# A first projection pass over six key heads with partial sums put aside, a tile-by-tile second pass, and a last feed-forward chunk in two halves

## The chip, the cores and the metric

The kernel runs as one program on 8 cores of a Trainium2 chip, one batch element of 2048 tokens on each core, with no exchange between cores. The metric is the device time of one execution in microseconds (us), taken on the slowest core. On each core TensorE (PE) multiplies, VectorE (DVE), ScalarE (ACT) and GpSimd (POOL) do the elementwise work, and DMA instructions are issued from SyncE (SP), ScalarE and GpSimd. GpSimd's DMAs convert f32 to bf16 on the way.

## The reference

One post-norm transformer layer, cut to what matters (batch 8, sequence 2048, width 4096, 32 query heads and 8 key/value heads of 128):

```
q = x @ wq.T;  k = x @ wk.T;  v = x @ wv.T          # 32, 8, 8 heads
q, k = rope(q), rope(k)
probs = softmax(causal(q @ k.T / sqrt(128)))        # 4 query heads per key head
x = layernorm(x + (probs @ v) @ wo.T)
row_scale = clip(mean(abs(weight), axis=1), 1e-8)
out = (x @ sign(weight).T) * row_scale * scale_param   # limited to +-1e6
x = layernorm(x + out)
```

## The kernel before, in words

Everything is kept transposed: 4096 features in 32 slices of 128 partitions, tokens along the free dimension. The order of the work is written out by hand, engine by engine, and semaphores tie the engines together.

**Projection.** `TILES` lists 224 output tiles. A k or q tile is one head by 512 tokens and takes 32 matmuls of 512 columns, one for each slice c of x; a v tile is 128 tokens by 256 features and takes 32 matmuls of 256 columns. Tiles 0 to 31 are k, 32 to 95 v, 96 to 143 the first 12 q heads. `project(n, c0, c1)` (L340) issues the matmuls of tile n for the slices c0 to c1. x is loaded in two halves of 1024 tokens, each as 32 slices (`load_x`, L1029, 0.5 MiB of f32 each), on GpSimd's queue, where `load_x(k)` for k from 8 on waits until slice k-8 has landed. The key weights come as strips of one head, 2 MiB of f32 each (L1036 to L1051). While a half of x is arriving, PE goes slice by slice over eight tiles at once, one in each PSUM bank (tiles 0 to 7 over the first half, L367 to L372, and tiles 12 to 19 over the second, L377 to L382); tiles 8 to 11 (heads 4 and 5) stand between them and run with all their slices in a row. A bank is freed (`free_bank`, L321) by DVE's rotation of the tile that held it: `rope_sin` and `rope_cos` (L553 to L576), four or five instructions that end in a write to one of three `pesp` buffers, which SP stores to DRAM (`spill`, L870). DVE does not write a `pesp` buffer until its last store has landed.

**Feed-forward weights.** Beside the v and q tiles, 64 units of 1 MiB of the feed-forward weight are loaded by SP into two buffers; ACT takes their signs (L717), DVE their absolute sums (`sign_sums`, L578). Four units make one of 16 groups, and PE turns a group's sums into row sums with two small matmuls (`row_sums(p)`, L356), at the place in its tile order that `RS_AT` gives: 3 tiles behind the group's last unit.

**Attention.** 640 steps of two key blocks (`PAIRS`): scores on PE, exponentials on ACT, masks on POOL for the blocks on the diagonal, block sums on DVE, products on PE. `MM_TO` spreads the matmuls of the last 80 q tiles over the first 605 steps as filler, tile after tile. From step `FILL0` = 614 on, two matmuls of the output projection fill each of 28 steps. SP's queue, written in steps too, stores rotated q tiles (`SPILL_AT`) and attention outputs (`END_AT`, six steps behind), loads q tiles (L867), the attention output (L936, L941, L951) and the output weights `WO` (L947). WO lies where the second half of x lay, so it waits for the last projection tile.

**Output projection and first norm.** 128 tiles of 32 matmuls (`wo_part`). The residual is added by DVE, sums and squares are gathered by ACT and POOL. `statistics(j)` (L494) is two f32 matmuls that sum over the features; `inverse_std` on ACT and `variance` on DVE make mean and inverse deviation. `STAT_C` and `STAT_D` name the tile behind which each one is issued.

**Feed-forward and second norm.** 128 tiles in four chunks of 512 tokens; each tile is 32 matmuls of 512 columns with fp8 sign weights (L538), two tiles for each 1 MiB load of `SG`, three buffers. DVE scales and adds the residual (L684, L688), ACT squares, POOL adds both to the sums (L1134, L1137). A chunk is normalised while the next one is computed (L696, L698). The last chunk has none behind it, so it is normalised in a tail: DVE does 21 of its 32 tiles (L705, L707), POOL 11 (L1142, L1144), each in two instructions of 512 columns, and SP and ACT store them.

Of the kernel before, what the change touches and what calls it, by code (L numbers as in the profile page):

```python
# [19 lines left out]
IC = D // 128  # L20
# [58 lines left out]
for _p in range(16):  # L79
    RS_AT.setdefault(UPOS[4 * _p + 3] + 3, []).append(_p)  # L80
# [11 lines left out]
MM_TO = [min(NM, (NM * (p + 1)) // SPAN) for p in range(NP + 3)]  # L92
DONE_AT = {}
for _p in range(NP):
    for _k in range((MM_TO[_p - 1] if _p else 0) // IC, MM_TO[_p] // IC):
        DONE_AT.setdefault(_p, []).append(NTA + _k)

# [25 lines left out]
FILL0 = 614  # L123
# [7 lines left out]
STATS = [(0, (2, 3)), (1, (4, 5)), (0, (2, 3)), (0, (4, 5)), (1, (2, 3)), (0, (4, 5)), (0, (4, 5)), (0, (4, 5))]  # L131
STAT_C = {64: (0, 1)}
STAT_D = {0: (2,), 32: (3,), 64: (4, 5), 96: (6,)}
FIRST = (0, 1, 2, 4)
SECOND = (3, 5, 6, 7)
# [11 lines left out]
for _q in range(3):  # L147
# [3 lines left out]
TAIL_V = [o for o in range(32) if o % 3 != 1]  # L151


def build_nc():
# [40 lines left out]
    ld_sg = ring("ld_sg", 3)  # L195
# [7 lines left out]
    st_out = ring("st_out", NZ2)  # L203

    consts, proj_mm, rope_a, rope_b, rope_out = (sem("consts"), sem("proj_mm"), sem("rope_a"),
# [32 lines left out]
    with ExitStack() as mem:  # L238
# [7 lines left out]
        with ExitStack() as part:  # L246
            pa = part.enter_context
            WVB = [pa(nc.sbuf_tensor(f"wvb{j}", [128, IC * 256], BF16)) for j in range(2)]
            SGS = [pa(nc.sbuf_tensor(f"sgs{j}", [128, 2048], FP8)) for j in range(2)]
# [21 lines left out]
    with ExitStack() as mem:  # L271
# [7 lines left out]
        with ExitStack() as part:  # L279
            pa = part.enter_context  # L280
            SG = [pa(nc.sbuf_tensor(f"sgb{j}", [128, IC * 256], FP8)) for j in range(3)]
# [27 lines left out]
    def mean_of(j):  # L309
        return bank(STATS[j][1][0])  # L310

    def rstd_of(j):
        return bank(STATS[j][1][1])

    with nc.Block() as block:

        @block.tensor
        def _(te):
# [10 lines left out]
            def wait_strip(n):  # L329
# [3 lines left out]
                elif kind == "q":  # L333
                    te.wait_ge(ld_w[h % 2], 48 + 16 * (h // 2 + 1))
                elif h < 4:
                    te.wait_ge(ld_w[h], 32)
                else:
                    te.wait_ge(ld_w[h if h < 6 else h - 6], 16 if h < 6 else 48)

            def project(n, c0, c1):  # L340
                kind, h, st = TILES[n]
                slot = h if kind == "k" and h < 6 else h % 2
                for c in range(c0, c1):
# [5 lines left out]
                    else:  # L349
                        mm = te.matmul(bank(BANK[n]), strip(slot)[:, c * 128:(c + 1) * 128],  # L350
                                       XT[st // 2][:, c * 1024 + (st % 2) * 512:c * 1024 + (st % 2 + 1) * 512],
                                       start=(c == 0), stop=(c == IC - 1))
                if c1 == IC:
                    mm.then_inc(proj_mm, 1)

# [11 lines left out]
            for c in range(IC):  # L367
                te.wait_ge(ld_x[c % 8], 16 * (c // 8 + 1))
                for n in range(8):
                    if c % 16 == 0:  # L370
# [832 lines left out]
```

## Time and profile before

| what | value |
|---|---|
| device time, median of 3 runs | 3771.33 us (3765.96 to 4026.32) |
| profiled execution, its own device time | 3762.49 us |
| span of its slowest core (core 6) | 3760.7 us, other cores from 3745.9 |
| PE busy | 3636.8 us, 97% of the span |
| DVE, ACT, POOL busy | 1834.6, 1188.2, 1083.1 us |
| HBM read, written | 547.37 MB, 192.94 MB |

Start times are us from the first instruction of the core. A figure in square brackets at a row's end is the time that the engine stood idle before the row, and what it waited for. A matmul's own duration in a row overlaps the next one; the pace of a long run of them is its length divided by their number.

### The profile page before, as it was taken

Reading aid. Unit: us, or ns where it says so; the run is one execution under the profiler, and the core shown is the slowest. Engines: PE = TensorE matmul, PEld = TensorE weight load, DVE = VectorE, ACT = ScalarE, POOL = GpSimd, SP = SyncE. Lnnn points to the kernel's source line nnn. Section 1 sums busy time; section 2 is a strip of 40 time slices with the busy share of each in tenths; the row PEclk is TensorE's granted clock in tenths of the full one; section 3 lists DMA queues with packets and bytes.
Section 4 is the critical chain, followed back from the end, with each engine's and each line's share of the span. In section 5 each row is a group of like instructions: output and inputs, shape, how many; then the busy total and the mean of one; then the engine's idle time right before and its main releaser. Section 6 shows DMA issues by size and latency. Waiting matters only on the chain.

```text
span 3760.7 us, 58159 instructions; the slowest of 8 cores (3745.9 to 3760.7 us)
## 1 busy us (share of the span) xinstructions
PE 3636.8 (97%) x18144; PEld 1768.7 (47%) x18144; DVE 1834.6 (49%) x2807; ACT 1188.2 (32%) x1563; POOL 1083.1 (29%) x1098
## 2 busy tenths in 40 slices
PE   5999999999999999999999999999999999999995
PEld 2448864444444444444434444444444444444442
DVE  0354568866777767777641110232222246556344
ACT  0003332216777777777650000111111011211100
POOL 2100000002333333333233333333333333333334
PEclk9999999999999999999999999999999999999997
DMA  9757987754655555554346444677873357677444
GB/s 164 122 105 196 219 236 217 208 138 78 112 101 113 109 113 105 116 113 84 128 155 216 168 143 153 199 232 225 235 216 116 118 169 241 209 234 235 150 158 136
DMA packets 256844, 609.92 MB, mean 162 GB/s; under 512 B 43296, under 2 KB 96544, under 8 KB 230688
## 3 DMA queue, kind: packets, MB, share of 16 engines
q1 hardware_dynamic: 178928, 410.34, 36.3%
q0 software_dynamic: 25344, 100.67, 17.4%
q10 hardware_dynamic: 52272, 95.18, 7.3%
q8 instruction: 154, 2.52, 0.3%
q14 instruction: 146, 1.20, 0.1%
HBM read 547.37 MB, written 192.94 MB: 197 GB/s over the span
## 4 chain that ended last, share of the span: by engine, by line
PE 92%; DMA 4%; DVE 1%; POOL 1%; issue 1%; ACT 0%; SPq 0%; POOLq 0%; DVEq 0%; ACTq 0%
PE ps_p L350 17%; PE ps_s L538 12%; PE ps_p L538 12%; PE ps_s L459 12%; PE ps_p L459 12%; PE ps_s L350 7%; PE ps_s L345 2%; DMA xtb<-xt 2%; PE ps_s L412 2%; PE ps_s L413 2%; PE ps_pv L439 2%; PE ps_pv L441 2%; PE ps_pv L350 2%; PE ps_den L350 2%; DMA str<-wf_s 2%; PE ps_pv L434 1%
## 5 line engine op out<-in xcount | busy, mean ns | idle before, releaser
L350 PE MATMUL ps_p<-xtb,str 128*128 128x512 bf16 x2880 | 729.3, 380 | 0.0
L764 ACT ACTIVATE pr<-ps_s 128x1024 bf16<-128x1024 f32 x384 | 391.8, 1021 | 183.7 <-PE ps_s L413 159.3
L538 PE MATMUL ps_p<-yb,sgb 128*128 128x512 bf16 x2048 | 447.9, 379 | 0.0
L538 PE MATMUL ps_s<-yb,sgb 128*128 128x512 bf16 x2048 | 447.2, 379 | 0.0
L350 PEld LDWEIGHTS ps_p<-xtb,str 128*128 128x128 bf16 x2880 | 277.3, 98 | 307.5 <-issue 3.2
L1134 POOL TENSOR_TENSOR s<-s,z 128x512 f32<-128x512 f32 x124 | 157.7, 1272 | 558.5 <-DVE z L688 558.5
L1077 POOL TENSOR_SCALAR_AFFINE_SELECT pr<-pr 128x512 bf16<-128x512 bf16 x256 | 172.2, 673 | 503.4 <-ACT pr L760 503.1
L538 PEld LDWEIGHTS ps_p<-yb,sgb 128*128 128x128 fp8e4 x2048 | 200.5, 98 | 242.9 <-issue 2.3
L538 PEld LDWEIGHTS ps_s<-yb,sgb 128*128 128x128 fp8e4 x2048 | 200.3, 98 | 241.7
L1117 POOL TENSOR_TENSOR s<-s,zt 128x512 f32<-128x512 f32 x124 | 157.5, 1270 | 538.8 <-DVE zt L670 538.8
L808 ACT ACTIVATE sq<-zt 128x512 f32<-128x512 f32 x128 | 80.7, 631 | 726.5 <-DVE zt L670 724.4
L350 PE MATMUL ps_s<-xtb,str 128*128 128x512 bf16 x1152 | 258.1, 381 | 39.3 <-DMA xtb<-xt 39.3
L826 ACT ACTIVATE sq<-z 128x512 f32<-128x512 f32 x128 | 80.6, 630 | 629.4 <-DVE z L688 629.4
L760 ACT ACTIVATE pr<-ps_s 128x1024 bf16<-128x1024 f32 (+1 forms) x256 | 202.5, 805 | 146.8 <-PE ps_s L409 124.2
L459 PE MATMUL ps_p<-yb,wob 128*128 128x512 bf16 x1024 | 228.2, 379 | 0.0
L670 DVE TENSOR_TENSOR zt<-ps_p,zt 128x512 f32<-128x512 f32 x64 | 44.3, 692 | 372.8 <-PE ps_p L459 288.3
L459 PE MATMUL ps_p<-b,wob 128*128 128x512 bf16 x1024 | 223.8, 379 | 0.0
L1087 POOL TENSOR_TENSOR at<-pvs,rec 128x512 bf16<-128x512 f32 x128 | 166.2, 1298 | 199.6 <-ACT rec L750 199.6
L459 PE MATMUL ps_s<-yb,wob 128*128 128x512 bf16 x1024 | 223.6, 379 | 0.0
L459 PE MATMUL ps_s<-b,wob 128*128 128x512 bf16 x1024 | 223.6, 379 | 0.0
L634 DVE TENSOR_TENSOR t<-pr 128x512 bf16<-128x512 bf16 (+1 forms) x320 | 141.3, 442 | 123.4 <-ACT pr L764 76.4
L670 DVE TENSOR_TENSOR zt<-ps_s,zt 128x512 f32<-128x512 f32 x64 | 44.3, 692 | 317.5 <-PE ps_s L459 313.9
(140 smaller groups left out, 5155.1 us busy)
## 6 DMA issues: line engine op xcount, KB each, us to landing
wob<-wo_scr SPq DMA_DIRECT2D x32, 2048.0 KB, 9.5
sgb<-sg_scr SPq DMA_DIRECT2D x64, 1024.0 KB, 7.0
wvb<-wf_s SPq DMA_DIRECT2D x40, 1024.0 KB, 7.3
str<-wq_s POOLq DMA_DIRECT2D x32, 1024.0 KB, 10.5
wo_scr<-wo_s POOLq DMA_DIRECT2D x64, 512.0 KB, 8.1
zt<-xt SPq DMA_DIRECT2D x128, 256.0 KB, 7.0
z_scr<-zt ACTq DMA_DIRECT2D x128, 256.0 KB, 5.3
zl<-z_scr SPq DMA_DIRECT2D x128, 256.0 KB, 7.1
```

The source lines that it names most:

```text
L350: mm = te.matmul(bank(BANK[n]), strip(slot)[:, c * 128:(c + 1) * 128], XT[st // 2][:, c * 1024 + (st % 2) * 512:c * 1024 + (st % 2 + 1) * ...
L459: mm = te.matmul(bank(RING[t % 4]), WO[k % 2][:, c * 256 + (o % 2) * 128:c * 256 + (o % 2) * 128 + 128], x_half(t)[:, c * 1024 + ch * 512: ...
L538: mm = te.matmul(bank(RING[t % 4]), SG[(t // 2) % 3][:, c * 256 + (o % 2) * 128:c * 256 + (o % 2) * 128 + 128], Y[:, (q % 2) * 16384 + c * ...
L634: ve.tensor_add(T1[:, c0:512], first, second).then_inc(padd, 1)
L670: ve.tensor_add(ZT[t % 4][:], bank(RING[t % 4]), ZT[t % 4][:]).then_inc(z_out, 1)
L760: sc.activation(pr[:].rearrange("p (b s) -> p b s", b=2)[:, :, c0:512], ps[:].rearrange("p (b s) -> p b s", b=2)[:, :, c0:512], AF.Exp, sc ...
L764: sc.activation(pr[:], ps[:], AF.Exp, scale=ISCALE).then_inc(exp_out, 1)
L808: sc.activation(SQ[t % 2][:], ZT[t % 4][:], AF.Square).then_inc(sq_out, 1)
L1077: gp.affine_select(view, view, pattern=[[-128, 2], [1, 256]], compare_op=ALU.is_ge, fill=0.0, base=0, channel_multiplier=-1).then_inc(sel_ ...
L1087: gp.tensor_tensor(AT[g % 3][:], PVS[g % 2][:], REC[g % 2][:], op=ALU.mult).then_inc(at_out, 1)
L1117: gp.tensor_tensor(s1, s1, ZT[t % 4][:], op=ALU.add).then_inc(acc_a, 1)
L1134: gp.tensor_tensor(s1, s1, z2[:], op=ALU.add).then_inc(acc2_a, 1)
```

## The change

Six things change; what is computed stays the same.

1. First half of x: `TILES` now begins with heads 4, 5, 2, 3, and heads 0 and 1 come as tiles 8 to 11. Over the slices 0 to 15 PE works on heads 0, 1, 2, 3 with eight tiles at once. The four partial sums of heads 0 and 1 are copied by DVE from PSUM to a buffer `PART`. Heads 4 and 5 take their banks and catch up on slices 0 to 15, then heads 4, 5, 2, 3 go over the slices 16 to 31, and last heads 0 and 1 do slices 16 to 31; DVE adds `PART` to them before their rotation. The key weights are loaded in pieces of 4, 12, 16 or 8 slices, in the order of use. SP loads the rotation tables when slice 16 of x has landed (before: slice 8). The last two slices of the first half are done tile by tile.
2. Second half of x: the slices 0 to 11 are done tile by tile (tiles 12 to 19), 12 to 27 slice by slice, 28 to 31 tile by tile.
3. `RS_AT`: row sums of groups 0 to 6 stand 7 tiles behind their unit, not 3.
4. Attention: the two last q tiles run in halves, so that the first half of that x buffer is free 32 matmuls before the end (`x_free`); WO is loaded then, at step 598, and `FILL0` is 607. SP's spills and stores come two steps later in its order, and its first three q loads two tiles earlier.
5. `STAT_C`: the statistics of the first norm are issued in the middle of the next tile.
6. The last feed-forward chunk is two halves of 256 tokens, 32 tiles each (`FT`, 160 tiles in all), with statistics of their own; its second half takes the weights in falling order and keeps the four pairs that are in the buffers. `SG` has four buffers. The tail normalises only the last 256 tokens.

```
-for _h in (0, 1, 2, 3):
+for _h in (4, 5, 2, 3):
     TILES += [("k", _h, 0), ("k", _h, 1)]
-for _h in (4, 5):
+for _h in (0, 1):
     TILES += [("k", _h, 0), ("k", _h, 1)]
...
-    RS_AT.setdefault(UPOS[4 * _p + 3] + 3, []).append(_p)
+    RS_AT.setdefault(UPOS[4 * _p + 3] + (7 if _p < 7 else 3), []).append(_p)
...
+MM = [(NTA + m // IC, m % IC) for m in range(NM - 2 * IC)]
+for _c in (0, 16):
+    for _n in (NT - 2, NT - 1):
+        MM += [(_n, _c + k) for k in range(16)]
...
-FILL0 = 614
+FILL0 = 607
...
+FT = [(q, o, 0, 512) for q in range(3) for o in range(32)]
+FT += [(3, o, 0, 256) for o in range(32)]
+FT += [(3, 2 * (15 - i) + k, 256, 256) for i in range(16) for k in range(2)]
...
-STAT_D = {0: (2,), 32: (3,), 64: (4, 5), 96: (6,)}
+STAT_D = {0: (2,), 32: (3,), 64: (4, 5), 96: (6,), 128: (7,)}
...
-            for c in range(IC):
+            for c in range(16):
                 te.wait_ge(ld_x[c % 8], 16 * (c // 8 + 1))
+                if c in (0, 4):
+                    te.wait_ge(ld_w[c // 4], 64)
+                for k in range(8):
+                    mm = te.matmul(bank(k), strip(k // 2)[:, c * 128:(c + 1) * 128],
...
+            for n in range(4):
+                te.wait_ge(part_out, n + 1)
+                project(n, 0, 16)
+            for c in range(16, IC - 2):
...
+            for n in range(8):
+                project(n, IC - 2, IC)
+
             for n in range(8, 12):
                 wait_strip(n)
                 free_bank(n)
-                project(n, 0, IC)
-            for c in range(IC):
+                project(n, 16, IC)
+
+            for n in range(12, 20):
+                free_bank(n)
+                for c in range(12):
+                    if n == 12:
+                        te.wait_ge(ld_x[c % 8], 16 * (4 + c // 8 + 1))
+                    project(n, c, c + 1)
+            for c in range(12, IC - 4):
...
+                if 8 <= n < 12:
+                    k = n - 8
+                    ve.tensor_tensor(ps, ps, PART[:, k * 512:(k + 1) * 512], op=ALU.add).then_inc(part_out, 1)
...
-            for p in range(NP + 8):
-                if p in SPILL_AT:
-                    spill(SPILL_AT[p])
-                if p - 6 in END_AT:
-                    g = END_AT[p - 6]
+            for p in range(NP + 9):
+                if p - 2 in SPILL_AT:
+                    spill(SPILL_AT[p - 2])
+                if p - 8 in END_AT:
+                    g = END_AT[p - 8]
...
-                if p == SPAN + 1:
-                    sy.wait_ge(proj_mm, NT)
+                if p == XFREE_STEP + 1:
+                    sy.wait_ge(x_free, 1)
```

**GpSimd's queue at the start.** Names: `str` and `wvb` hold the key strips of two heads each, `xtb` holds x. Before:

```order
L1037 DMA str<-wk_s 128x2048 x2
L1037 DMA wvb<-wk_s 128x2048 x2
L1033 DMA xtb<-xt 128x1024 x8
L1042 DMA str<-wk_s 128x2048 x2
L1042 DMA wvb<-wk_s 128x2048 x2
L1033 DMA xtb<-xt 128x1024 x24
L1046 DMA wvb<-wk_s 128x4096 x2
L1033 DMA xtb<-xt 128x1024 x32
```

And in the changed kernel:

```order
L1135 DMA str<-wk_s 128x512 x2
L1135 DMA wvb<-wk_s 128x512 x2
L1130 DMA xtb<-xt 128x1024 x4
L1135 DMA str<-wk_s 128x1536 x2
L1135 DMA wvb<-wk_s 128x1536 x2
L1130 DMA xtb<-xt 128x1024 x12
L1135 DMA wvb<-wk_s 128x2048 x2
L1135 DMA wvb<-wk_s 128x1024 x4
L1130 DMA xtb<-xt 128x1024 x8
L1135 DMA wvb<-wk_s 128x1024 x4
L1130 DMA xtb<-xt 128x1024 x8
L1135 DMA str<-wk_s 128x2048 x2
```

The first slice of x stands behind 1 MiB of weights and no longer behind 4 MiB; the sum up to the second half of x (12 MiB of weights, 16 MiB of x) is the same, in 20 weight loads where there were 10.

**PE where the first half of x ends.** `ps_s`, `ps_pv`, `ps_den` and `ps_p` are PSUM, eight banks in all, four of them `ps_s`. Before:

```order
L350 MATMUL ps_p<-xtb,wvb 128x512 x2
L350 MATMUL ps_s<-xtb,wvb 128x512 x128
L350 MATMUL ps_pv<-xtb,str 128x512
L350 MATMUL ps_den<-xtb,str 128x512
L350 MATMUL ps_p<-xtb,str 128x512 x2
L350 MATMUL ps_s<-xtb,wvb 128x512 x4
```

And in the changed kernel:

```order
L392 MATMUL ps_p<-xtb,wvb 128x512 x4
L392 MATMUL ps_s<-xtb,str 128x512 x64
L392 MATMUL ps_pv<-xtb,str 128x512 x12
L392 MATMUL ps_den<-xtb,str 128x512 x12
L392 MATMUL ps_p<-xtb,str 128x512 x24
L392 MATMUL ps_s<-xtb,wvb 128x512 x48
```

Tiles 8 to 11 shrink from 128 matmuls to 64, since half of their sum was put aside; behind them each of the tiles 12 to 19 does 12 slices in a row before the round over eight banks begins.

**SP near the end of attention.** `qt` are q tiles on their way in (`qt2`, `qt0`, `qt1` here those of steps 606, 612 and 620), `at` attention outputs, `pesp` rotated q tiles, `wob` the output weights. Before:

```order
L867 DMA qt2<-q_scr 128x512
L867 DMA qt0<-q_scr 128x512
L924 DMA at_scr<-at2 128x512
L867 DMA qt1<-q_scr 128x512
L947 DMA wob0<-wo_scr 128x8192
L947 DMA wob1<-wo_scr 128x8192
```

And in the changed kernel:

```order
L1042 DMA wob0<-wo_scr 128x8192
L1042 DMA wob1<-wo_scr 128x8192
L1019 DMA at_scr<-at1 128x512
L962 DMA qt2<-q_scr 128x512
L962 DMA qt0<-q_scr 128x512
L962 DMA qt1<-q_scr 128x512
```

The two loads of 2 MiB now stand ahead of three q loads instead of behind them.

## Rows read from the trace of the kernel before

**Rows 1.** PE's waits, whole span: us in total, times, longest.

```profile
PE ps_s L350 <- DMA xtb<-xt: 39.3, 7, 21.6
PE ps_p L362 <- DVE absp L592: 8.8, 1, 8.8
PE ps_s L412 <- DMA qt<-q_scr: 4.9, 1, 4.9
PE ps_pv L512 <- POOL s L1137: 4.7, 1, 4.7
```

**Rows 2.** Timeline of PE, 0 to 300 us: start, length, work, idle before.

```profile
49.91 1.86 PE L350 MATMUL ps_s<-xtb,str 128*128 128x512 bf16 x4 [12.16 <-DMA xtb<-xt]
...
104.58 29.43 PE L350 MATMUL ps_s<-xtb,wvb 128*128 128x512 bf16 x128 [4.59 <-DMA wvb<-wk_s]
...
138.76 0.58 PE L350 MATMUL ps_s<-xtb,wvb 128*128 128x512 bf16 x1 [2.71 <-DVE pesp L576]
...
196.08 7.07 PE L350 MATMUL ps_pv<-xtb,wvb 128*128 128x512 bf16 x32 [1.80 <-DVE pesp L576]
```

**Rows 3.** Chain of waits in order of time: full-pace runs of matmuls.

```profile
223.87 27.63 PE ps_s L350 x128
...
300.08 13.97 PE ps_s L345 x128
...
3696.76 13.83 PE ps_s L538 x64
```

**Rows 4.** Timeline of POOL, its DMA issues at the start.

```profile
8.89 0.53 POOL L1042 DMA_DIRECT2D str<-wk_s  x1 [0.81 <-DMA str<-wk_s]
...
20.14 0.53 POOL L1042 DMA_DIRECT2D wvb<-wk_s  x1 [3.36 <-DMA wvb<-wk_s]
...
35.41 0.53 POOL L1033 DMA_DIRECT2D xtb<-xt  x1 [1.26 <-DMA xtb<-xt]
...
114.25 0.53 POOL L1033 DMA_DIRECT2D xtb<-xt  x1 [15.64 <-DMA xtb<-xt]
...
131.02 0.53 POOL L1033 DMA_DIRECT2D xtb<-xt  x1 [0.89 <-DMA xtb<-xt]
```

**Rows 5.** Timeline of DVE: first and last of the twelve rotations of tiles 0 to 11.

```profile
98.58 0.69 DVE L559 TENSOR_TENSOR tmp<-ps_s,sinb 64x512 f32<-64x512 f32 x1 [97.24 <-PE ps_s L350]
...
137.93 0.69 DVE L576 TENSOR_TENSOR pesp<-tmp,ps_s 128x512 bf16<-128x512 f32 x1
```

**Rows 6.** Timeline of POOL: the load of the fourth v strip.

```profile
392.54 0.53 POOL L1054 DMA_DIRECT2D wvb<-wv_s  x1 [56.09 <-PE ps_pv L345]
```

**Rows 7.** Groups by form: one 256-column and one 512-column addition of DVE.

```profile
L592 DVE TENSOR_TENSOR absp<-absp,red 128x256 f32<-128x256 f32 x48 | 20.4, 425 | 5.0
...
L705 DVE TENSOR_TENSOR z<-z,ps_pv 128x512 f32<-128x512 f32 x21 | 14.3, 681 | 1.6 <-ACT ps_den L788 1.6
```

**Rows 8.** Timeline of all engines in the tail.

```profile
3715.32 1.56 PE L512 MATMUL ps_pv<-s,oned 128*128 128x512 f32 x2 [4.75 <-POOL s L1137]
3716.68 1.91 PE L514 MATMUL ps_den<-s,oned 128*128 128x512 f32 x2
...
3721.74 0.69 DVE L705 TENSOR_TENSOR z<-z,ps_pv 128x512 f32<-128x512 f32 x1 [1.61 <-ACT ps_den L788]
...
3750.33 0.69 DVE L707 TENSOR_TENSOR z<-z,ps_den 128x512 f32<-128x512 f32 x1
```

**Rows 9.** Stretches: length, busy us of each engine, granted clock, DMA share, GB/s.

```profile
300.00:400.00 100.00, 100.00 (x920) 89.75 (x919) 52.60 (x26) 35.79 (x43) 1.06 (x2) 1.00 0.86 213
...
1889.00:1903.00 14.00, 8.75 (x41) 3.15 (x40) 9.47 (x17) 11.74 (x16) 6.47 (x7) 1.00 0.69 264
...
3400.00:3700.00 300.00, 300.00 (x1388) 136.00 (x1386) 135.87 (x201) 37.57 (x60) 107.32 (x88) 1.00 0.53 169
```

**Rows 10.** Line L947, the WO loads: us from issue to landing.

```profile
DMA to landing us min/median/max: 7.9/10.4/12.9
```

**Rows 11.** DMA issues, 3400 to 3700 us: count, KB each, median us to landing.

```profile
zt<-z_scr SPq DMA_DIRECT2D x44, 256.0 KB, 7.4
```

More of the change, by code:

```diff
@@ L146 @@
 NORM_AT = {}
-for _q in range(3):
+for _q in range(4):
     for _o in range(32):
@@ L248, in build_nc @@
             WVB = [pa(nc.sbuf_tensor(f"wvb{j}", [128, IC * 256], BF16)) for j in range(2)]
+            with ExitStack() as early:
+                PART = early.enter_context(nc.sbuf_tensor("part", [128, 2048], F32))
             SGS = [pa(nc.sbuf_tensor(f"sgs{j}", [128, 2048], FP8)) for j in range(2)]
@@ L280, in build_nc @@
             pa = part.enter_context
[L281 removed]
+            SG = [pa(nc.sbuf_tensor(f"sgb{j}", [128, IC * 256], FP8)) for j in range(4)]
         al(nc.sbuf_tensor("hold_wo", [128, 2 * IC * 256], BF16))
@@ L309, in mean_of, with z2_part, sum_columns @@
     def mean_of(j):
-        return bank(STATS[j][1][0])
+        return bank(STATS[j][2][0])[:, 0:STATS[j][1]]
     def rstd_of(j):
-        return bank(STATS[j][1][1])
+        return bank(STATS[j][2][1])[:, 0:STATS[j][1]]
+    def z2_part(part, o):
+        q, c0, w = PARTS[part]
+        return Z2[(32 * q + o) % NZ2][:, c0:c0 + w]
+    def sum_columns(t):
+        q, o, c0, w = FT[t]
+        return S1[:, c0:c0 + w], S2[:, c0:c0 + w]
     with nc.Block() as block:
@@ L525, in _ @@
                     te.wait_ge(ld_b[3], 64)
-                wo_part(t, NFILL if t < 2 else 0, IC)
-                for j in STAT_C.get(t, ()):
-                    statistics(j)
-            for t in range(128):
-                q, o = t // 32, t % 32
+                if t - 1 in STAT_C:
+                    wo_part(t, 0, 16)
+                    for j in STAT_C[t - 1]:
+                        statistics(j)
+                    wo_part(t, 16, IC)
+                else:
+                    wo_part(t, NFILL if t < 2 else 0, IC)
+            for t, (q, o, c0, w) in enumerate(FT):
                 if t >= 4:
@@ L544, in _ @@
                     statistics(j)
-            statistics(7)
+            statistics(8)
         @block.vector
@@ L592, in sign_sums @@
                     ve.tensor_add(ABSP[p % 2][:], ABSP[p % 2][:], RED[:]).then_inc(abs_out, 1)
+            for k in range(4):
+                ve.wait_ge(part_mm, k + 1)
+                ve.tensor_copy(PART[:, k * 512:(k + 1) * 512], bank(k)).then_inc(part_out, 1)
             ve.wait_ge(ld_cos, 32)
@@ L997, in _ @@
                         sy.dma_start(out=SG[k][:], in_=d_sg[k]).then_inc(ld_sg[k], 16)
-            for t in range(128):
-                q, o = t // 32, t % 32
+            for t, (q, o, c0, w) in enumerate(FT):
                 if t < 4:
```

250 lines of the change are left out of this document (149 added, 101 removed).

## The prediction

> **What bounds the kernel now.** I read the waits of PE first, then its timeline over the first 300 us, GpSimd's load queue and DVE's rotations beside it, then the tail. PE is busy 97% of the span and runs at full pace for most of it. Of its waits over the whole span four are long enough to matter [rows 1]: 39.3 us for slices of x, 8.8 for the row sums of one weight group, 4.9 for a q tile in attention, 4.7 for the last statistics. Full pace is 27.63/128 = 0.216 us for 512 columns, 13.97/128 = 0.109 for 256 [rows 3]. So whatever is gained must come out of three places where PE stands or is done.
>
> *The first pass.* Tile 20 starts at 196.1 us [rows 2]. The 20 tiles ahead of it are 640 matmuls, 138.1 us. So 58 us are lost there: 21.6 before the first matmul, 12.2 before slice 8, 4.6 for heads 4 and 5, the rest for single slices, banks and restarts. A gap costs more than its length: behind the gap of 4.59 us a run of 128 matmuls took 29.43 us instead of 27.63 [rows 2, 3], the clock being back at 1.2 GHz for a while, so 1.8 us on top. The loads have no gap. Weight loads of 1 MiB land 3.75 us apart (8.89 to 20.14, three of them), slices of 0.5 MiB 1.97 apart (slice 0 at 21.6, slice 7 at 35.4), and from slice 0 to slice 32 (114.2) 26 MiB pass in 92.6 us: 3.56 us for 1 MiB [rows 1, 4].
>
> *The row sums.* One wait of 8.8 us. GpSimd puts a v strip of 4 MiB into the same engines at 392.5 [rows 6], and the unit loads stand behind it.
>
> *The tail.* The last matmul ends at 3696.76 + 13.83 = 3710.6 [rows 3], the span at 3760.7: 50.1 us. They are 11.1 to the first normalisation on DVE (3721.7), 29.3 for its 21 tiles (to 3751.0), 9.7 for the last store and the end [rows 8].
>
> **First pass, new.** The volume up to slice 32 is the same (28 MiB and 2 of tables), so slice 32 still lands at about 114. What changes is what PE can do until then. I carry the 3.56 us through the new queue. Slice 0 stands behind 3 MiB less: 21.6 - 3 x 3.75 = 10.4. Slice 3: 15.7; slice 4, behind 3 MiB of weights: 28.2; slice 15: 47.7; heads 4 and 5: 54.9; slice 16: 63.8; slice 23, with the tables beside it: 83.4; slice 24: 92.3; slice 31: 104.8; heads 0 and 1: 111.9. PE does a slice in 8 x 0.216 = 1.73 and loses 1.6 to 1.8 at each restart. It ends slice 15 at 50.6, heads 4 and 5 (64 matmuls, 13.8) at 70.4, slice 23 at 85.1, slice 31 at 108.3, heads 0 and 1 (again 13.8) at 127.3. Then tile 12 follows its slices and ends with slice 11 of that half (slice 43), which lands at 131.0 [rows 4]. Seven tiles of twelve matmuls take 18.1: 149.3.
>
> Here DVE is the other limit. Its twelve rotations took 98.6 to 138.6, 40.0 us [rows 5]. They now start at 105.2 and carry four additions of 512 columns (0.68 each [rows 7], 0.8 with the gap): the twelfth ends at 148.4, and only then tile 19 has its bank. With that and a restart I put the end of the 12-slice runs at 151.8. Sixteen slices of eight matmuls (27.6) and eight runs of four (6.9) follow; all slices are there by then. Tile 20 starts at 186.3, and its wait of 1.8 for a bank is gone, since the tiles now end 0.86 us apart and the first one's rotation is 6 us ahead. **-9.8 us.** The four copies to PART (0.7 each) lie in the wait for heads 4 and 5. Bounds: with no restart and banks in time, 111.9 + 13.8 + 55.3 = 181.0, so -15; if the rotations wait longer for their stores, nothing. On ten more loads: twice a slice less a weight load, 2 x 1.97 - 3.75, leaves 0.2 us a load that does not go with the bytes, 2 us in all, the bound on the losing side.
>
> The Trainium skill (DMA: Bandwidth & Descriptors, Bandwidth) advises DMAs of 1 MiB or more and gives each a fixed part of about 2 us. Ten more loads would by that be an estimated 20 us; the 0.2 above speaks against it as long as loads overlap.
>
> **Row sums.** Four tiles later is 4 x 3.49 = 14 us for a wait of 8.8. **-8.8.** What is late next: the groups behind it get the same 14 us, groups 7 on none, while PE comes 8.8 earlier. No wait shows there in the rows, which says only that they are not late now. Bounds 0 and -8.8. I take the whole, as the v strip's load has passed by then.
>
> **Last chunk and tail.** The 256 columns of DVE take 0.425 us, the 512 take 0.681 [rows 7]. The tail's 42 instructions save 0.26 each: **-11.0**. The chain of 11.1 ahead of it (two on DVE, two on POOL, two pairs of matmuls, four on ACT and DVE) I scale by the same 0.62: **-4.2**; bounds 0 and -5.5. POOL's 11 tiles are taken to shrink alike, with half the columns; if they kept their whole length, the 11.0 would be lost, which is the bound on that side. On the other side: 64 tiles of 3.49 are 223.5, 32 of 6.92 were 221.3: **+2.2**. The statistics at tile 96 wait for POOL's sums, which come 4.75 us after the tile before ended [rows 8]; tile 96 now covers only 3.49: **+1.3**. The statistics added at tile 128 are half of 3.4 us (3715.32 to 3718.7 [rows 8]): **+1.7**; their sums are of 256 columns and in time. Behind these waits stand only the next tiles on PE; DVE runs up to three tiles behind before a bank is missed, and that is 10 us. Sum of this part -10.0.
>
> **Attention and its end.** Before, steps 605 to 613 and the last one have no filler, and PE stands 14.0 - 8.75 = 5.3 us of them [rows 9]. Now steps 605, 606 and 635 to 642 have none: again ten. The same filler is moved, not added, and the exposed steps now end the stage. WO's two loads take 12.9 us from issue to landing [rows 10] and now precede the q tile of step 606; from step 598 there are eight steps of up to 8.2 matmuls, 1.78 us, some 13 us. That tile may come 0 to 2 us late. The 4.9 us for a q tile [rows 1] stay: around the 7 MiB load ahead of it SP's order is unchanged. The last two q tiles share their banks sooner, 16 matmuls (3.8 steps) behind the tile before: a bank up to 1 us late. SP's later stores have two steps of slack. I take **0**, bounds -5.3 and +6.5. The statistics in the middle of a tile move work with no wait now: 0.
>
> **Sum.** -9.8 - 8.8 - 11.0 - 4.2 + 2.2 + 1.3 + 1.7 + 0 = -28.6. From the profiled execution's 3762.5 that is 3733.9. The runs shown have their median at 3771.3 and their lowest at 3766.0, 8.8 and 3.5 us above it, as executions of one kernel differ; the middle of these three figures is 3766.6, and from it the sum gives **3738**.
>
> **Rivals.**
> *A, the rotations eat the first pass.* If the pesp stores land later beside denser loads and each rotation takes 4.2 us instead of 3.3, the twelfth ends 10 us later (158) and tile 19 and all behind it with it. For it: PE waited 2.71 us for a rotation at 138.8 [rows 2]. Against: the loads are as dense now. 3748.
> *B, slower: the last chunk is bound by its DMAs.* Two half tiles last 6.98 us and need 1 MiB of weights, 0.25 of z and, while chunk 2 is stored, 0.5 of stores: 1.83 MB, 263 GB/s; from tile 128 on 1.57 MB, 225 GB/s. From 263 GB/s on this decides. If the engines gave only the 213 GB/s of 300 to 400 us [rows 9], the pairs would take 8.6 and 7.4: 16 x 1.6 + 14 x 0.4 = 31 us: 3769, slower than before by 3. Against: 169 GB/s at a share of 0.53 is 319 at full share [rows 9]. z tiles land in 7.4 us [rows 11] and are due in about 7.5, which DVE's slack covers.
> *C, the row-sum wait moves* to a later group and keeps its 8.8: 3747.
> *D, each extra load costs its fixed part* of 2 us on the shared queue, and PE's matmuls all come 20 us later in the first pass: 3758; the distances of 1.97 and 3.75 [rows 1, 4] make it unlikely.
> *E, the end of attention gains* its 5.3 us and the first pass 3 more: 3730.
>
> **How the numbers follow.** Forecast 0.60, A 0.15, B 0.07, C 0.08, D 0.04, E 0.06. The range: the forecast's own terms spread it over 3728 to 3748 (first pass -15 to 0, attention -5 to +6, rarely together); with A, C, E and most of D it is 3722 to 3757, and B and the far ends, under 2 in 10, stay out. A measurement of this kernel tells about 2% (75 us) from no change. That would take more than all 50 us of the tail and half of the first pass; B's bounds do not reach it the other way. So within 2%: 0.96, 0.02 on either side.
>
> **What would show it.** Right: first matmul near 10 us, tile 20 near 186, no wait of PE for row sums, last matmul to end 34 to 36 us, a wait of about 1.3 before the statistics at tile 96, tiles of the last chunk at 3.49. Wrong: slice 32 later than 118 (D), the twelfth rotation after 155 (A), gaps of PE for SG or a DMA share near 1.0 in the last 224 us before the tail (B), a new wait for row sums (C).

## The result

| | before | changed |
|---|---|---|
| median of the runs beside each other | 3814.61 us (22 runs, 3762.53 to 4397.21) | 3747.49 us (22 runs, 3744.22 to 4442.92) |
| ratio, 95% interval | 1 | 0.9955 [0.9937, 0.9973] |
| profiled execution, span of its slowest core | 3762.49, 3760.7 (core 6) | 3745.57, 3743.9 (core 3) |

Executions in which all cores of one die, or of both, run at a lower clock are in both medians and not in the ratio. By the ratio the change is worth 0.3 to 0.6%, 10 to 24 us; between the two profiled executions it is 16.9 us. The forecast was 28.6 us of gain and 3738; measured is about 60% of that gain. The time lies inside the stated range of 3722 to 3757, but the size of the gain was wrong, and three terms made it so.

PE's waits over the whole span of the slowest core, to be held against [rows 1]:

```profile
PE ps_s L416 <- DMA xtb<-xt: 22.1, 2, 13.9
PE ps_s L485 <- DMA qt<-q_scr: 11.7, 2, 8.8
PE ps_s L392 <- DMA xtb<-xt: 9.0, 4, 6.5
PE ps_pv L392 <- DMA xtb<-xt: 7.4, 5, 2.1
PE ps_pv L589 <- POOL s L1241: 4.4, 2, 3.1
```

The wait for row sums is gone. The waits for x are 38.5 us in all, as before (39.3), but lie elsewhere. The wait for q tiles in attention has grown from 4.9 to 11.7 us and is now two waits. The statistics cost 4.4 us in two places, where it was 4.7 in one.

PE's timeline at the start (start, length, work, idle before), against [rows 2]:

```profile
13.90 1.44 PE L416 MATMUL ps_s<-xtb,str 128*128 128x512 bf16 x3 [13.90 <-DMA xtb<-xt]
...
135.92 0.59 PE L392 MATMUL ps_pv<-xtb,str 128*128 128x512 bf16 x1 [1.99 <-DMA xtb<-xt]
137.15 0.58 PE L392 MATMUL ps_pv<-xtb,str 128*128 128x512 bf16 x1 [0.64 <-DMA xtb<-xt]
137.53 5.17 PE L392 MATMUL ps_den<-xtb,str 128*128 128x512 bf16 x12
...
192.61 7.07 PE L392 MATMUL ps_pv<-xtb,wvb 128*128 128x512 bf16 x32
```

and GpSimd's queue beside it, against [rows 4]. Each load of a slice is issued when the slice eight places ahead has landed, so these two rows date the landings of slices 32 and 43:

```profile
115.52 0.53 POOL L1130 DMA_DIRECT2D xtb<-xt  x1 [7.34 <-DMA xtb<-xt]
...
137.54 0.53 POOL L1130 DMA_DIRECT2D xtb<-xt  x1 [0.70 <-DMA xtb<-xt]
```

PE starts 3.5 us later than the 10.4 forecast. Tile 12 follows its slices one by one (the two waits at 136 and 137) and ends with slice 43. From that landing to tile 20 PE has no wait: 55.1 us. The matmuls alone would take 52.7 of them at 0.216 us each. The rest went with the clock: behind the waits of tile 12 the twelve matmuls of tile 13 took 5.17 us, 0.43 each, and the granted clock from 134 to 140 us was 0.50, its level of 1.2 GHz. Tile 20 starts at 192.6, forecast 186.3.

The last chunk and the tail, against [rows 8]:

```profile
3486.88 1.10 PE L589 MATMUL ps_pv<-s,oned 128*128 128x512 f32 x2 [1.25 <-POOL s L1241]
...
3712.91 1.19 PE L589 MATMUL ps_pv<-s,oned 128*128 128x256 f32 x2 [3.13 <-POOL s L1241]
...
3717.20 0.42 DVE L792 TENSOR_TENSOR z<-z,ps_pv 128x256 f32<-128x256 f32 x1 [1.18 <-ACT ps_den L876]
3717.72 0.42 DVE L794 TENSOR_TENSOR z<-z,ps_den 128x256 f32<-128x256 f32 x1
...
3718.58 0.42 DVE L794 TENSOR_TENSOR z<-z,ps_den 128x256 f32<-128x256 f32 x1
```

A normalised tile now takes DVE 0.86 us (3717.72 to 3718.58), 18 us for 21 of them, where it took 29.3. The wait at tile 96 is 1.25 us, forecast 1.3.

The slowest core alone misleads here, and the most useful table is one by stage over all cores. It is worked out from each core's timeline in the two profiled executions: the start of the first v tile, the length of the stretch to attention, of attention, of the output projection to the first feed-forward tile, of the four chunks, and of the tail.

| us | first v tile | to attention | attention | to feed-forward | chunks | tail | span |
|---|---|---|---|---|---|---|---|
| before, core 6 | 279.0 | 575.2 | 1088.0 | 875.6 | 892.4 | 50.5 | 3760.7 |
| changed, core 3 | 275.5 | 564.4 | 1095.3 | 876.9 | 897.4 | 34.4 | 3743.9 |
| difference | -3.5 | -10.8 | +7.3 | +1.3 | +5.0 | -16.1 | -16.8 |
| before, mean of 8 | 275.3 | 568.2 | 1090.8 | 875.7 | 893.0 | 50.7 | 3753.7 |
| changed, mean of 8 | 271.9 | 564.6 | 1093.0 | 876.4 | 897.5 | 34.3 | 3737.5 |
| difference | -3.5 | -3.6 | +2.1 | +0.7 | +4.5 | -16.4 | -16.1 |
| forecast | -9.8 | -8.8 | 0 | 0 | +5.2 | -15.2 | -28.6 |

The right half of the forecast is right to 1.3 us; the 0.7 us that the stretch to the feed-forward part grew in the mean show as no wait of PE, and their cause is open. The left half is where the gain went missing. Core 6, from which every row of the prediction was read, had the latest first v tile of all eight, the longest stretch to attention (564.4 to 575.2 over the cores; 564.4 is the length without a wait for row sums) and the shortest attention.

### The profile page after: what moved, and what is told of

It is laid out like the page before. It is cut to its first block, busy times and chain, and to the rows that moved or that the text cites. A ratio compares the mean times of both kernels' runs of the same rounds, so it can differ in the third digit from the quotient of the medians.

```text
span 3743.9 us, 61188 instructions; the slowest of 8 cores (3730.8 to 3743.9 us)
## 1 busy us (share of the span) xinstructions
PE 3643.7 (97%) x19172; PEld 1870.5 (50%) x19172; DVE 1864.7 (50%) x2944; ACT 1193.3 (32%) x1598; POOL 1087.5 (29%) x1172
## 3 DMA queue, kind: packets, MB, share of 16 engines
q14 instruction: 152, 1.25, 0.1%
## 4 chain that ended last, share of the span: by engine, by line
PE 93%; DMA 4%; DVE 1%; issue 1%; POOL 0%; ACT 0%; SPq 0%; DVEq 0%; ACTq 0%; POOLq 0%
PE ps_p L392 16%; PE ps_s L619 12%; PE ps_s L532 12%; PE ps_p L619 12%; PE ps_p L532 12%; PE ps_s L392 7%; PE ps_s L387 3%; DMA xtb<-xt 3%; PE ps_s L485 2%; PE ps_s L486 2%; PE ps_pv L512 2%; PE ps_pv L514 2%; PE ps_den L392 2%; PE ps_pv L392 2%; PE ps_s L480 1%; PE ps_pv L507 1%
## 5 line engine op out<-in xcount | busy, mean ns | idle before, releaser
L619 PE MATMUL ps_p<-yb,sgb 128*128 128x512 bf16 (+1 forms) x2560 | 450.7, 336 | 0.0
L619 PE MATMUL ps_s<-yb,sgb 128*128 128x512 bf16 (+1 forms) x2560 | 449.8, 336 | 0.0
L619 PEld LDWEIGHTS ps_p<-yb,sgb 128*128 128x128 fp8e4 x2560 | 250.7, 98 | 194.5 <-issue 2.3
L619 PEld LDWEIGHTS ps_s<-yb,sgb 128*128 128x128 fp8e4 x2560 | 250.3, 98 | 193.0
L1238 POOL TENSOR_TENSOR s<-s,z 128x512 f32<-128x512 f32 (+1 forms) x155 | 163.3, 1053 | 551.4 <-DVE z L777 551.4
L921 ACT ACTIVATE sq<-z 128x512 f32<-128x512 f32 (+1 forms) x160 | 87.1, 545 | 623.6 <-DVE z L777 589.0
L392 PE MATMUL ps_s<-xtb,str 128*128 128x512 bf16 x1088 | 237.3, 379 | 1.4 <-DMA str<-wk_s 1.4
```

What stands on the lines that cost most here:

```text
L619: mm = te.matmul(bank(RING[t % 4])[:, 0:w], SG[SG_SLOT[m]][:, c * 256 + (o % 2) * 128:c * 256 + (o % 2) * 128 + 128], Y[:, (q % 2) * 16384 ...
L1238: gp.tensor_tensor(s1, s1, z2, op=ALU.add).then_inc(acc2_a, 1)
```

## The experiments

Twelve runs follow, in four groups (the first four of the table below "changed", the next four, y_attn with wo_y, and old_first with new_first), each group on one chip and beside the kernel before. The kernel before was not profiled again beside them; its row is from the first execution. The columns are the ratio to the kernel before with its interval, and means over the cores of the profiled execution in us: landing of slice 43, start of the first v tile, stretch to attention, attention. A star marks runs in which two cores are left out of the means; the last finding below is about them.

| run | ratio | slice 43 | first v | to attention | attention |
|---|---|---|---|---|---|
| before | 1 | 131.0 | 275.3 | 568.2 | 1090.8 |
| changed | 0.9955 [0.9937, 0.9973] | 134.6 | 271.9 | 564.6 | 1093.0 |
| after_again | 0.9936 [0.9913, 0.9958] | 132.8 | 270.2 | 565.7 | 1095.0 |
| row_back | 0.9963 [0.9943, 0.9983] | 133.1 | 270.2 | 573.8 | 1093.2 |
| attn_back | 0.9932 [0.991, 0.9953] | 132.4 | 270.0 | 564.5 | 1092.6 |
| pieces | 0.9951 [0.9925, 0.9978] | 133.6 | 270.7 | 564.7 | 1093.7 |
| first_only* | 1.002 [1.0, 1.004] | 131.7 | 268.7 | 568.2 | 1090.7 |
| row_only | 1.0003 [0.9985, 1.0021] | 132.1 | 276.4 | 564.4 | 1091.0 |
| w8* | 0.9972 [0.9958, 0.9986] | 130.3 | 272.5 | 566.6 | 1093.3 |
| y_split | 0.9933 [0.9913, 0.9952] | 129.9 | 267.1 | 564.4 | 1084.4 |
| y_attn* | 0.9912 [0.988, 0.9945] | 130.2 | 267.4 | 564.4 | 1082.0 |
| wo_y* | 0.9908 [0.9874, 0.9942] | 129.8 | 267.2 | 564.5 | 1081.1 |
| old_first | 0.9929 [0.9916, 0.9941] | 130.9 | 275.1 | 564.4 | 1081.4 |
| new_first* | 0.9929 [0.9916, 0.9943] | 129.4 | 266.3 | 564.5 | 1081.2 |

### The changed kernel once more

**after_again**, no edit.

> The changed kernel once more, as the measure for the three runs beside it. If its gain of some 17 to 21 us is made of stages as the two traces say (means over the eight cores: -3.5 up to the first v tile, -3.6 from there to attention, +2.1 in attention, +4.5 in the feed-forward part, -16.4 in the tail), each of these comes again within 2 us and the ratio is 0.993 to 0.997. If the stages were chance of one execution, they come out differently by 5 us or more.

Every stage came again within 2 us, and the ratio is 0.9936. On this chip the first v tile started at 270.2 and slice 43 landed at 132.8, 1.7 and 1.8 us earlier than in the first execution. Loads differ by one or two us between executions and chips, so a difference of that size needs a partner on the same chip.

### Row sums

**row_back**, all row sums at their old distance:

```diff
-    RS_AT.setdefault(UPOS[4 * _p + 3] + (7 if _p < 7 else 3), []).append(_p)
+    RS_AT.setdefault(UPOS[4 * _p + 3] + 3, []).append(_p)
```

> The changed kernel with all row sums 3 tiles behind their unit, as before. Theory 1 (mine, a read of one core): the wait of 8.8 us is the kernel's, so the slowest core gets 8.8 us longer. Theory 2: the wait is one core's, at other cores 0 to 4 us; the mean from the first v tile to attention grows by 3 to 4 us, from 564.6 to 568, and the slowest core by whatever its own wait is, 0 to 9. Rival 3: with the first pass as it is now no core waits there, and nothing changes.

The stretch to attention grew by 8.1 us in the mean (573.8 for 565.7), with waits on every core, from 1.8 to 13.3 us in sum. That is the shape of theory 2, a wait of another length on each core, at twice its size. On the slowest core (7):

```profile
PE ps_p L406 <- DVE absp L677: 9.6, 3, 6.2
```

**row_only**, the opposite edit alone on the kernel before.

> The kernel before with the row sums four tiles later for the first seven groups, and nothing else. Theory 1, the wait for row sums is there on every core but of different length (first v tile to start of attention was 564.4 to 575.2 us before, mean 568.2, and is 564.4 without a wait): that stretch falls to 564.4 to 565 on all cores, 3 to 4 us in the mean and 5 to 8 on the slowest core, the whole by -3 to -8. Theory 2, the wait moves to a later group when the first pass is the old one: the stretch stays over 567 in the mean.

The stretch is 564.4 us on all eight cores, 3.8 under the mean of before, as theory 1 said, but the time is not told from that of before (1.0003, where theory 1 had 3 to 8 us off). So the shift was worth 4 us here and 8 in row_back. It is tempting to put the difference down to the new first pass, which brings PE earlier while the sums stay. The run first_only, below, speaks against that: it has the new first pass with the old distance and needs 568.2 us for the stretch, no more than the kernel before. The loads of the chip or of the execution are left as the likelier cause, and no run here settles it. My term of 8.8 was the largest wait of the eight cores of before, not what the change removes from the time.

### The first pass

**first_only**, the first pass and its loads alone on the kernel before (parts 1 and 2 of the change).

> The kernel before with the new first pass alone (six key heads over the first 16 slices, four partial sums put aside and added back, tiles 12 to 19 tile by tile over their first 12 slices, the new order of loads); row sums, attention and last chunk as before. Theory 1, the term of the prediction was read from one core and is worth what all cores show: the first v tile starts 3 to 5 us earlier in the mean (near 271 for 275.3), and the row sums, three tiles behind their last unit as before, make PE wait 6 to 13 us in the mean, since PE comes earlier and the units do not: the start of attention moves by 0 to 1 us, the whole by less than 2. Theory 2, the first pass is worth its 10 us and something else of the change took it back: first v tile near 265, start of attention 8 to 10 us earlier, the whole near -9.

The six cores start the first v tile at 268.7, 7.7 us ahead of row_only on the same chip, and need 568.2 to attention, with waits for row sums of 0.6 to 5.3 us. That is between the two theories: more than 3 to 5 us at the v tile, less than 6 to 13 us of waits behind it. The time did not fall (1.002), for the reason under old_first.

**pieces**, the eight loads of 256 KiB for slices 16 to 31 cut in two, 8 loads more for the same bytes:

```diff
-            load_k((4, 5, 2, 3), 16, 24, ld_w[3])
+            load_k((4, 5, 2, 3), 16, 20, ld_w[3])
+            load_k((4, 5, 2, 3), 20, 24, ld_w[3])
...
-            load_k((4, 5, 2, 3), 24, 32, ld_w[4])
+            load_k((4, 5, 2, 3), 24, 28, ld_w[4])
+            load_k((4, 5, 2, 3), 28, 32, ld_w[4])
```

> The changed kernel with the eight loads of eight weight slices each in the first pass split into sixteen of four, same bytes. Theory 1: a load has a price of its own, about 0.4 us (slice 32 landed 3.7 us later in the mean with ten more loads), so slice 32 lands another 3 us later, at 117 to 118, and the first v tile starts 3 us later. Theory 2: loads go by bytes; slice 32 stays at 114 to 115 in the mean. Rival: a fixed part of 2 us a load, 16 us later.

Slice 32 landed at 115.0 for 113.5 in the mean, the first v tile started 0.5 us later: at most 0.2 us for a load that brings no bytes of its own. Over the cores slice 32 landed between 110.3 and 120.3, so 1.5 us is small beside the spread: theory 1's 3 us and the rival's 16 are out, and whether a load costs 0.2 us or nothing is not told.

**w8**, eight slices tile by tile in the second half, for twelve:

```diff
-                for c in range(12):
+                for c in range(8):
...
-            for c in range(12, IC - 4):
+            for c in range(8, IC - 4):
```

> The changed kernel with tiles 12 to 19 going tile by tile over 8 slices for 12. Theory 1, the landing of the last slice of the tile-by-tile part decides (the first v tile follows slice 43 by a nearly fixed time on every core): slice 39 lands 6 to 7 us ahead of slice 43, 0.9 us more PE work stands behind it, so the first v tile starts 5 to 6 us earlier, near 265 in the mean for 270.2. Theory 2, the bank of tile 19 decides as well, which comes free with the twelfth rotation at 150 us: tile 19 would start at 139 and waits for it, and 200 matmuls (43.2 us) stand behind for 172 (37.2): the first v tile starts 0 to 3 us later, near 270 to 273, with a PE wait of 8 to 11 us for a rotation of DVE.

Theory 2. The first v tile starts at 272.5 us on the six undisturbed cores, 2.3 later than in after_again and, on the same chip, 3.8 later than in first_only, though slice 39 lands ahead of 43. PE's timeline on core 5 shows the step of the rotations:

```profile
134.98 1.89 PE L392 MATMUL ps_s<-xtb,wvb 128*128 128x512 bf16 x8 [1.88 <-DVE pesp L661]
138.75 1.89 PE L392 MATMUL ps_s<-xtb,wvb 128*128 128x512 bf16 x8 [1.88 <-DVE pesp L661]
...
146.28 1.89 PE L392 MATMUL ps_s<-xtb,wvb 128*128 128x512 bf16 x8 [1.88 <-DVE pesp L661]
```

A tile's bank comes every 3.77 us, a rotation with its addition, and eight matmuls fill 1.73 of them. With twelve slices the landing of slice 43 is the limit: the twelfth rotation ended at 150.5 in the changed kernel and tile 19 began at about 155. Neither number of slices is far from the other limit.

### Attention

**attn_back**, part 4 of the change undone (old tile order, `FILL0` = 614, WO behind the last projection tile, stores at their old steps).

> The changed kernel with the attention part undone (order of the last two q tiles, load of the output weights at the end of projection, fillers from step 614, SP's stores two steps earlier). Theory 1 (the prediction): the part is worth 0, nothing changes by more than 1 us. Theory 2: the output weights ahead of three q tiles cost the second wait of 2 to 3 us, and the part as a whole costs 2 to 3 us, so this run is that much faster: attention 1090.9 us in the mean instead of 1093.0, one wait for a q tile instead of two.

Attention fell from 1095.0 to 1092.6 us, and one wait for a q tile was left on each core instead of two. Part 4 costs 2.4 us as it stands. The other wait, 6.9 to 9.7 us, is older than the change.

**y_split**, the attention output loaded in seven transfers three steps apart:

```diff
+                if 0 <= p - H1_STEP - 2 < 21 and (p - H1_STEP - 2) % 3 == 0:
+                    c = 4 * ((p - H1_STEP - 2) // 3)
+                    sy.dma_start(out=Y[:, c * 1024:(c + 4) * 1024].rearrange("p (c s) -> p c s", c=4),
+                                 in_=d_at[c:c + 4, :, 0:1024].rearrange("c p s -> p c s")).then_inc(ld_b[c // 16], 16)
```

(the two loads of 4 and 3 MiB go, and PE waits for the four and three transfers).

> The changed kernel with the attention output loaded into Y as seven transfers of 1 MiB, three steps apart, in place of one of 4 MiB and one of 3 MiB issued together. Theory 1, the wait of PE for a q tile near 1846 us (8.75 us on the profiled core, 7 to 11 on the others) is the 7 MiB standing ahead of it in the queue: the wait goes, and attention falls from 1093 to 1095 us in the mean to 1085 to 1088, the whole by 6 to 8. Theory 2, the wait has to do with the spill of a projected tile and with the order of steps on SyncE, not with the size of the load: the wait stays over 5 us and the whole within 2.

Theory 1, and by a little more than it said: 1084.4 us, 8.6 under the profiled changed kernel, 10.6 under after_again and 8.9 under w8, which ran on the same chip. The ratio (0.9933) does not show it beside that of after_again (0.9936), since two of its six executions have the two late cores of the last finding; the quickest executions are 3729.4 and 3743.5 us. SyncE's queue in the changed kernel shows the mechanism:

```profile
1818.56 0.37 SPq L1031 DMA_DIRECT2D yb<-at_scr  x1
1819.13 4.79 SPq L1036 DMA_DIRECT2D yb<-at_scr  x1
1824.11 8.13 SPq L969 DMA_DIRECT2D q_scr<-pesp  x1
1832.33 3.37 SPq L1019 DMA_DIRECT2D at_scr<-at  x1
1835.86 3.20 SPq L962 DMA_DIRECT2D qt<-q_scr  x3
```

The second load takes SyncE 4.8 us to issue, and the store of 128 KiB behind it, otherwise 0.32 us, takes 8.1. This store and the next one hold SyncE for 11.5 us; the q loads that PE needs are issued behind them at 1835.9, and PE waits 8.75 us for one until 1846.2. The bytes are the same in y_split, but spread over 32 us, and no issue among them takes over 0.62 us. The edit cuts the load and spreads it at once, so which of the two is needed is not shown. What is left in y_split is the same thing at WO, where the q tile is 1.5 to 4.5 us late on PE over the eight cores. SyncE's queue on core 0 of y_split:

```profile
1848.91 0.80 SPq L1042 DMA_DIRECT2D wob<-wo_scr  x2
1849.81 0.38 SPq L1019 DMA_DIRECT2D at_scr<-at  x1
1851.61 10.26 SPq L962 DMA_DIRECT2D qt<-q_scr  x3
```

**y_attn**, y_split with attn_back, and **wo_y**, y_split with the two WO loads behind the q loads of steps 601 and 603:

```diff
-                if p == XFREE_STEP + 1:
+                if p == 601:
                     sy.wait_ge(x_free, 1)
                     sy.wait_ge(st_wo, 1024)
-                    for k in range(2):
-                        sy.dma_start(out=WO[k][:], in_=d_wo[k]).then_inc(ld_wo[k], 16)
+                if p in (601, 603):
+                    k = (p - 601) // 2
+                    sy.dma_start(out=WO[k][:], in_=d_wo[k]).then_inc(ld_wo[k], 16)
```

> The changed kernel with both: the attention output loaded into Y in seven transfers of 1 MiB, and the change's part on the end of attention undone (projected tiles in their old order, filler from step 614, WO loaded behind the last projected tile, spills and stores of the attention output at their old steps). Theory 1, the two are independent: the q tile wait behind the 7 MiB goes (attention -8 to -10 as with the split alone) and the wait of 1.5 to 4.5 us for a q tile behind the two loads of WO goes too, while ten steps without filler stand before the end as before: attention 1081 to 1084 us in the mean, last execution times near 3727 to 3731, 16 to 18 us under the changed kernel's. Theory 2, part 4 of the change is worth its 5 us of exposed steps once the wait is gone: attention 1086 or more.

> The changed kernel with the seven loads of Y and, besides, the two loads of WO at steps 601 and 603, each behind the q tile due there, in place of both together at the step after the x buffer is free. Theory 1, the second wait (1.5 to 4.5 us for a q tile, three issues of q tiles taking 10.3 us on SyncE behind 4 MiB) is the place of the WO loads: it goes, attention 1081 to 1083 us in the mean, the filler that needs WO may wait for it up to 2 us. Theory 2, the two 2 MiB loads delay the q tiles wherever they stand: a q tile wait of 2 to 4 us stays and attention is 1084 to 1086.

Both lose the second wait: 1082.0 and 1081.1 us. So the place of the two loads was the whole cost of part 4. With it mended part 4 is 0.9 us ahead of the old order, not 5, and that is little beside the spread of the cores (3 to 4 us in either run). These are the fastest versions of the study, 0.991 of the kernel before, their quickest executions at 3726 and 3727 us beside 3759 for the kernel before.

### The first pass on the slowest core

**old_first**, wo_y with the first pass and its loads as before the change, and **new_first**, wo_y again beside it.

> The kernel of the run wo_y (seven loads of Y, WO behind the q tiles, all else as changed) with the first pass and its order of loads as before the change. Theory 1, the new first pass is worth about 5 us in the mean of the cores and no more: first v tile near 275 to 276 for 270 us, the undisturbed cores 4 to 6 us later, executions from 3732 to 3736. Theory 2, it is worth nothing on the slowest core, since with the new first pass some executions show two neighbouring cores at a granted clock of 0.81 between 100 and 260 us, some 20 us late (in 10 of 17 and 8 of 17 executions on two chips, with the old one in 1 of 18 and 1 of 10): then most executions of this kernel lie within 6 us of each other and the median is at or under that of the other, 3734 for 3733 to 3740. Theory 2 without its clock part: no execution differs so between the two, and the median is 5 us above.

> The kernel of the run wo_y once more, beside old_first on one chip. Theory 1: undisturbed executions at 3726 to 3730, the ratio 0.9905 to 0.9925, that of old_first 0.001 to 0.0015 above. Theory 2: in a third or more of its executions two neighbouring cores are some 20 us late at a granted clock of 0.81 between 100 and 260 us, and the median is 3733 to 3745.

The same ratio, 0.9929, and medians of 3734.9 and 3735.9 us. Yet six cores of new_first start the first v tile at 266.3, 8.8 us ahead of old_first, and end at 3717 to 3722 while old_first's end at 3726 to 3733. The other two cores end at 3734 and 3732. Stretches of PE (length, PE busy, granted clock, DMA share, GB/s) for such a core, core 4 of wo_y:

```profile
80.00:90.00 10.00, 6.61 (x31) 1.00 1.07 172
90.00:100.00 10.00, 8.09 (x30) 0.83 1.07 169
100.00:110.00 10.00, 10.00 (x40) 0.81 1.06 168
...
150.00:180.00 30.00, 30.00 (x116) 0.81 0.43 61
...
260.00:270.00 10.00, 10.00 (x47) 0.98 0.05 15
```

and for core 3 of the same execution:

```profile
150.00:180.00 30.00, 30.00 (x141) 1.00 0.53 96
```

For some 160 us the granted clock stays at 0.81, between its two levels of 1.2 and 2.4 GHz, and 116 matmuls pass where 141 do elsewhere, 0.259 us each for 0.213. That core reaches the first v tile at 289.3 us. The time of a program on eight cores is that of its last core, so one such pair takes the gain of the other six. Theory 1 holds for the undisturbed cores, at 8 us and not 5; theory 2 holds for the time. What the first pass gives where no pair is late shows best in y_attn and wo_y: of their executions that count, those without a pair took 3726.0 to 3731.8 us, beside 3733.2 to 3736.3 for old_first on another chip; the only one of new_first without a pair took 3733.0, so how much of the 8.8 us reaches the time is not settled.

## Why the prediction was partly wrong

**First pass, -9.8 forecast: -3.5 measured.** The step that failed is the landing of slice 43, carried over unchanged at 131.0 from one core of one execution. It came at 137.5 on the profiled core and 134.6 in the mean. The queue up to the first half's end was well forecast: heads 0 and 1, forecast for 111.9, let PE start at 112.3, and slice 32 came at 115.5 where "about 114" was said. The first slice was late, 13.9 for 10.4, so that four loads of 256 KiB did not land in the time of 1 MiB; but that delay was down to 0.4 us by heads 0 and 1 and is not what cost the gain. From slice 32 to slice 43 it took 22.0 us on the profiled core and only 16.8 on core 6 of before, the core that was read; the means over the cores are 20.1 and 20.2. By the means of the cores both slices came later than before, by 3.7 and 3.6 us. The ten extra loads explain up to 2 us of that (pieces). The rest does not come again where the two orders ran side by side on one chip: slice 43 lands 0.4 us (first_only, row_only) and 1.5 us (new_first, old_first) earlier with the new one. Why it was late in the first execution stays open.

At the other end, core 6 of before needed 148.0 us from slice 43 to the first v tile, the mean core 144.3. From the mean the same working gives about 7 us, which is near what undisturbed cores show when slice 43 lands in time (7.7 us in first_only beside row_only, 8.8 in new_first beside old_first).

What PE does behind slice 43 was forecast in its size: 55.3 us from there to tile 20 (131.0 to 186.3), and 55.1 came. In eight profiled programs with this first pass and twelve slices the first v tile follows slice 43 by 135.7 to 140.0 us on every undisturbed core. But the agreement to 0.2 us is in part luck. The forecast had 2.5 us in it for the twelfth rotation and a restart (151.8 for 149.3); no bank was waited for, and the 2.4 us over the matmuls' own 52.7 came with the lower clock in tile 13.

**Row sums, -8.8: -10.8 on the slowest core, -3.6 in the mean.** The step that failed is "I take the whole", not the mechanism: the wait went from the core that had 8.8 us of it. But three of the eight cores had none to lose. Of the eight cores the profile shows the one that came last, and it had this wait and the latest first v tile besides. When the wait goes, the next slowest core sets the time, and row_only, which removes it from all cores, took 1.0003 of the time of before (0.9985 to 1.0021). The sum of PE's longest waits on the slowest core is a bound on the gain, not the gain.

**Attention, 0: +7.3 and +2.1.** The bounds were -5.3 and +6.5, so the profiled core lies outside them. I wrote that WO's loads, now ahead of q tiles, might make one 0 to 2 us late, and took 0 for it. That is the step that failed: they did, by 2.9 on the profiled core, and undoing the part gave 2.4 back in the mean. The rest of the 7.3 is again the choice of core: the wait behind the 7 MiB was 4.9 on core 6 of before, 4.9 to 9.7 over its cores, 8.8 on core 3 now. I saw that wait in the rows and called it unchanged, which is so, but read it as a late q tile and not as a blocked queue; mending it gave 8.6 to 10.6 us of attention.

**Last chunk and tail, -10.0 net: -11.1 and -11.9.** Every term held to 1 us: tiles of DVE at 0.86 us, 11.2 us for 21 of them (forecast 11.0); the chain ahead from 11.1 to 7.7 us, so -3.4 (forecast -4.2); the wait at tile 96 1.25 (1.3); the chunks +4.5 to +5.0 (+5.2). The end behind DVE's last tile, for which nothing was forecast, fell from 9.7 to 8.6 us.

**The rivals.** A, the rotations: the twelfth ended at 150.5, forecast 148.4 and rival from 155 on, so it did not decide, but w8 shows how close it is. B, the last chunk bound by its DMAs: no; there is no wait of PE between 3490 and 3700 us, at a DMA share of 0.69 and 217 GB/s. C, the row sums move: not on the profiled core; 1.0 us on another core of that execution, 1.5 and 3.4 us on two cores of after_again. D, each extra load costs 2 us: no, at most 0.2 in pieces. The Trainium skill (DMA: Bandwidth & Descriptors, Anatomy of one DMA — SWDGE (gpsimd) path) puts a fixed part of about 2 us on each DMA; eight more loads of one queue moved slice 32 by 1.5 us and not by 16, so here it does not add up. E did not come. The stretch of the last chunk from which B is answered (length, busy us of PE, its weight loads, DVE, ACT and POOL, granted clock, DMA share, GB/s), against the last row of [rows 9]:

```profile
3490.00:3700.00 210.00, 210.00 (x1922) 188.14 (x1920) 116.82 (x241) 27.08 (x64) 82.61 (x118) 1.00 0.69 217
```

## What to carry to other kernels

Make the table by stage for every core of the profile before adding up waits. The core that is shown is the last, so its waits tend to be the largest of the eight, and a term read from it alone gives back the difference to the next core. An early part that ends with a load is bound by that load's landing: work out from which landing on PE runs without a wait, and how much stands behind it, and give the landing a range of some us of its own. In this kernel a transfer of 3 or 4 MiB held up the issue of whatever stood behind it in SyncE's queue, and that hurt where a small load was needed soon: look at the length of the issues there, and cut and spread the large load or put the urgent ones ahead of it.

## What was not expected of the hardware

**A queue that blocks its engine.** SyncE issues a store of 128 KiB in 0.32 us. Behind transfers of 4 and 3 MiB one such issue took 8.1 us, behind two of 2 MiB three issues of q loads took 10.3. The same 7 MiB in pieces of 1 MiB, spread over 32 us, cost PE nothing. Whether the bytes ahead count or the number of rows that they are made of, no run tells.

**Two cores at 0.81.** With the new first pass two neighbouring cores of an execution (6 and 7, 2 and 3, 4 and 5) can stay at a granted clock of 0.81. Five of the profiled executions have such a pair. In all five both cores enter it together and leave it together some 160 us later: from 40 to 201 us in first_only and new_first, from 100 to 261 us in w8, y_attn and wo_y. They reach the first v tile 9 to 24 us behind the mean of the other six. In the executions that were not profiled only the mean clock of each core is on record. Among those that count in the ratios, both cores of a pair have a mean of 0.987 or less in 25 of 78 with the new first pass and in 4 of 73 with the old one (most others read 0.989 or more). On one chip it was 0 of 23 with the new pass, on the others 25 of 55. The Trainium skill (TensorE: Matmul & The Clock Gate, Seeing it yourself) tells of a limiter of peak current that takes a whole die to 13/16 of the clock once a third core of it runs dense matmuls, and holds it while the load lasts. The ratio agrees: 13/16 is 0.81, and 0.213 us over 0.259 is 0.82. The rest differs in these runs: it holds two cores of the four of a die while the other two read 0.98 in the mean (cores 6 and 7 of wo_y from 100 to 200 us), and it ends though the load goes on. Its cause in this kernel is therefore not shown. That the new pass brings it on is a count and not a mechanism: no experiment here changed PE's pattern in the first 100 us alone, so which part of it matters, and why one chip is spared, stays open.
